# Attention stage: GpSimd makes the arguments of six of 32 steps, VectorE those of 26, ScalarE adds no query

### Which function is being tuned?

```python
def _L2_attn_ref(x, Wx, Wt, bt, Wa, ba):
    EPS = 1e-07
    k = x @ Wx
    q = x @ Wt
    h = jnp.tanh(q[:, :, None, :] + k[:, None, :, :] + bt)
    e = jnp.exp(jnp.einsum('bijq,qo->bij', h, Wa) + ba[0])
    s = jnp.sum(e, axis=-1, keepdims=True)
    a = e / (s + EPS)
    v = jnp.einsum('bij,bjd->bid', a, x)
    return v
...
    h = h + _L2_attn_ref(_layernorm(h, axis=-1), L2_attn_Wx, L2_attn_Wt, L2_attn_bt, L2_attn_Wa, L2_attn_ba)
    h = h + _L2_ffn_ref(_layernorm(h, axis=-1), L2_ffn_router_w, L2_ffn_w_gate, L2_ffn_w_up, L2_ffn_w_down)
```

### What was edited?

The steps whose arguments VectorE doesn't make are now six (3, 8, 12, 18, 23, 28) instead of four (8, 15, 17, 24). GpSimd makes them, with a tensor_scalar of two operations: the query is added, and the sum multiplied by 1.0. They go to the same buffers, and ScalarE takes all 32 tangents in place over 128x2048. GpSimd waits for a free buffer as VectorE does, signals a semaphore of its own (pooled), and does the roots of the norms at fixed places between its arguments.

```diff
@@ -2422,9 +2422,10 @@
     ones_in = sig("ones_in", 0)
     xt_ps, xt_sb, kq_ps, kq_sb, xa_kept = sig("xt_ps", 2), sig("xt_sb", 2), sig("kq_ps", 2), sig("kq_sb", 2), sig("xa_kept", 32)
 
-    BIASED = (8, 15, 17, 24)
-    args_before = lambda step: step - sum(b < step for b in BIASED)
-    arg, th, used = sig("arg", CS - len(BIASED)), sig("th", CS), sig("used", CS)
+    POOLED = (3, 8, 12, 18, 23, 28)
+    PROJ_ROOTS, ROUTE_ROOT = ((1, 2, 4), 3)
+    args_before = lambda step: step - sum(b < step for b in POOLED)
+    arg, pooled, th, used = sig("arg", CS - len(POOLED)), sig("pooled", len(POOLED)), sig("th", CS), sig("used", CS)
     ex, tr_ps, et, o_ps, den, ha_sb = sig("ex", 2), sig("tr_ps", 2), sig("et", 2), sig("o_ps", 1), sig("den", 2), sig("ha_sb", 2)
 
 
@@ -2519,19 +2520,31 @@
         @block.gpsimd
         def _(pool):
             nc.gpsimd.memset(XA[:, :, D:D + 1], 1.0).then_inc(ones_in.sem, 1)
-            for i in range(1, PAIRS):
-                norm.gpsimd(pool, i - 1)
+            def arguments(n, i, step):
+                if n * CS + step >= NBUF:
+                    pool.wait_ge(used.sem, used.at(n, step - NBUF + 1))
+                for cc in range(CG):
+                    last = nc.gpsimd.tensor_scalar(ARG(n, step)[:, cc, :], KU[:, i * T:(i + 1) * T], query(n, step, cc), 1.0, ALU.add, ALU.mult)
+                last.then_inc(pooled.sem, 1)
+
             for n in range(COUNT):
-                if n == COUNT - 1:
-                    norm_c.gpsimd(pool, 0)
-                norm2.gpsimd(pool, n)
+                if n and n % NC_ == 0:
+                    pool.wait_ge(kq_sb.sem, kq_sb.at(n // NC_ - 1, 2))
+                for k, step in enumerate(POOLED):
+                    if n == 0 and k in PROJ_ROOTS:
+                        norm.gpsimd(pool, PROJ_ROOTS.index(k))
+                    if n and k == ROUTE_ROOT:
+                        norm2.gpsimd(pool, n - 1)
+                    arguments(n, n // NC_, step)
+            norm_c.gpsimd(pool, 0)
+            norm2.gpsimd(pool, LAST)
             batch_gpsimd(pool)
             mixture_gpsimd(pool)
 
         @block.vector
         def _(dve):
             def arguments(n, i, step):
-                if step in BIASED:
+                if step in POOLED:
                     return
                 if n * CS + step >= NBUF:
                     dve.wait_ge(used.sem, used.at(n, step - NBUF + 1))
@@ -2714,15 +2727,11 @@
                     nc.scalar.activation(TH, GATE[:, :, :], ACT.Tanh, scale=0.5).then_inc(th_sb.sem, 1)
 
             def tanh(n, i, step):
-                if step in BIASED:
-                    if n * CS + step >= NBUF:
-                        act.wait_ge(used.sem, used.at(n, step - NBUF + 1))
-                    for cc in range(CG):
-                        last = nc.scalar.activation(ARG(n, step)[:, cc, :], KU[:, i * T:(i + 1) * T], ACT.Tanh, bias=query(n, step, cc))
+                if step in POOLED:
+                    act.wait_ge(pooled.sem, pooled.at(n, POOLED.index(step) + 1))
                 else:
                     act.wait_ge(arg.sem, arg.at(n, args_before(step) + 1))
-                    last = nc.scalar.activation(ARG(n, step), ARG(n, step), ACT.Tanh)
-                last.then_inc(th.sem, 1)
+                nc.scalar.activation(ARG(n, step), ARG(n, step), ACT.Tanh).then_inc(th.sem, 1)
 
             def project(i, step):
                 if step == 6:
```

### What does the profiler show before the change?

How to read it: one execution, slowest core, us unless ns; L and a number is a source line. 1 busy time by engine, 2 the same in 40 slices (tenths; PEclk the granted TensorE clock), 3 DMA queues, 4 the chain that set the end, 5 groups by cost and what they waited for, 6 DMA issues and landing times.

```text
span 2173.0 us, 31530 instructions
## 1 busy us (share of the span) xinstructions
PE 1809.0 (83%) x11836; PEld 943.3 (43%) x11836; DVE 1739.1 (80%) x4785; ACT 1300.7 (60%) x1355; POOL 302.5 (14%) x360
## 2 busy tenths in 40 slices
PE   6998998898766679999999999999999989764930
PEld 3565755676421124444344444344444464433620
DVE  3677558677777789999999999999999989893632
ACT  1222122232236999999999999999999821110410
POOL 6000012010343000000000000000000000056046
PEclk9899999897778999999999999999999999876965
DMA  5501000000001200000000000000000010012832
GB/s 157 206 1 40 1 18 12 4 1 1 1 0 38 74 1 1 1 1 1 1 1 1 1 1 1 1 1 1 1 1 1 1 78 1 0 71 68 230 98 76
DMA packets 45799, 64.97 MB, mean 30 GB/s; under 512 B 7744, under 2 KB 35920, under 8 KB 44880
## 3 DMA queue, kind: packets, MB, share of 16 engines
q1 hardware_dynamic: 39472, 48.25, 6.8%
q0 software_dynamic: 6176, 14.71, 2.4%
HBM read 37.77 MB, written 23.07 MB: 28 GB/s over the span
## 4 chain that ended last, share of the span: by engine, by line
ACT 46%; PE 8%; POOL 5%; issue 4%; DVE 4%; DMA 0%; POOLq 0%; DVEq 0%
ACT KM L2724 23%; ACT aa_args_and_rf_wgu L2724 12%; ACT KM L2721 5%; POOL KM L2069 3%; POOL queues L2043 3%; ACT ST L2714 2%; ACT aa_args_and_rf_wgu L2721 2%; PE bank L2360 2%; PE bank_pair L1914 1%; ACT t512a L2686 1%; PE bank L2351 1%; PE bank_pair L2372 1%; DVE big L1804 1%; PE bank L2829 1%; PE bank_pair L1923 0%
## 5 line engine op out<-in xcount | busy, mean ns | idle before, releaser
L2724 ACT ACTIVATE KM<-KM 128x2048 f32<-128x2048 f32 x299 | 582.5, 2060 | 8.0 <-DVE KM L2540 8.0
L2540 DVE TENSOR_SCALAR KM<-big 128x512 f32<-128x512 f32 x1196 | 489.6, 485 | 16.8 <-PE bank L2875 10.7
L2875 PE MATMUL bank<-KM,w_a_wa 128*32 128x512 f32 x2736 | 366.7, 611 | 69.0 <-ACT KM L2724 50.8
L204 POOL TENSOR_TENSOR nrstd<-nrstd,minus_half 128x4 f32<-128x4 f32 (+1 forms) x80 | 78.5, 1005 | 1629.2 <-DVE nrstd L181 1629.0
L2724 ACT ACTIVATE aa_args_and_rf_wgu<-aa_args_and_rf_wgu 128x2048 f32<-128x2048 f32 x149 | 298.7, 2061 | 1.5 <-DVE aa_args_and_rf_wgu L2540 1.5
L2540 DVE TENSOR_SCALAR aa_args_and_rf_wgu<-big 128x512 f32<-128x512 f32 x596 | 244.8, 485 | 1.3 <-PE bank L2875 0.8
L2875 PE MATMUL bank<-aa_args_and_rf_wgu,w_a_wa 128*32 128x512 f32 x1360 | 182.4, 612 | 29.5 <-ACT aa_args_and_rf_wgu L2724 21.0
L2829 PEld LDWEIGHTS bank<-rf_wd,ST 128*128 128x128 f32 x992 | 120.4, 191 | 98.2 <-issue 85.7
L2875 PEld LDWEIGHTS bank<-KM,w_a_wa 128*32 128x32 f32 x2736 | 55.3, 108 | 206.1 <-ACT KM L2724 107.8
L2846 PE MATMUL bank_pair<-XT,aa_args_and_rf_wgu 128*128 128x256 f32 x512 | 142.9, 403 | 1.0 <-DVE ST L2612 1.0
L2829 PE MATMUL bank<-rf_wd,ST 128*128 128x128 f32 x992 | 142.8, 287 | 0.4 <-DVE h L2627 0.3
(11 more groups left out here) (446 smaller groups left out, 2899.8 us busy)
## 6 DMA issues: line engine op xcount, KB each, us to landing
queues<-zeros SPq DMA_DIRECT2D x1, 8192.0 KB, 24.0
KM<-queues SPq DMA_DIRECT2D x32, 256.0 KB, 3.9
results<-KM SPq DMA_DIRECT2D x32, 256.0 KB, 3.9
aa_args_and_rf_wgu<-in_w SPq DMA_DIRECT2D x1, 4096.0 KB, 13.7
mf_tv<-in_task_W SPq DMA_DIRECT2D x1, 2048.0 KB, 9.3
la_v<-in_task_W SPq DMA_DIRECT2D x1, 2048.0 KB, 8.8
big<-XN SPq DMA_DIRECT2D x8, 256.0 KB, 2.6
aa_args_and_rf_wgu<-in_wgu SPq DMA_DIRECT2D x1, 2048.0 KB, 8.3
```

The costliest lines, as they stand in the source:

```text
L204: self.nc.gpsimd.tensor_tensor(self.m.nrstd[s][:, 0:self.tiles], self.m.nrstd[s][:, 0:self.tiles], self.m.minus_half[:, 0:self.tiles], ALU ...
L2540: last = nc.vector.tensor_scalar(ARG(n, step)[:, cc, :], KU[:, i * T:(i + 1) * T], q, None, ALU.add)
L2724: last = nc.scalar.activation(ARG(n, step), ARG(n, step), ACT.Tanh)
L2875: last = nc.tensor.matmul(m.bank[g][32 * cc:32 * cc + 32, :], w["a_wa"][:, 30 - 2 * k:62 - 2 * k], ARG(n, step)[:, cc, :], start=k == 0, s ...
```

### How fast was the old version?

| | |
|---|---|
| time, median of 3 (lowest, highest) | 2173.7 us (2173.5, 2176.3) |
| the profiled execution: time, span | 2174.78 us, 2173.0 us |
| mean granted TensorE clock | 0.922 |
| busy: TensorE, its weight loads | 1809.0 us (83%), 943.3 us (43%) |
| busy: VectorE | 1739.1 us (80%) |
| busy: ScalarE | 1300.7 us (60%) |
| busy: GpSimd | 302.5 us (14%) |

### What was expected?

ScalarE was taken to bound the attention stage: 2.6 us less per set, 41.6 us over 16 sets, of which 34 us were counted because TensorE is close, giving 2140 us, range 2128 to 2235.

### What happened to the run time?

The kernel now needs 0.64% more time.

The changed kernel took 2191.9 us against 2176.1 us for the kernel before, medians of nine executions each. The ratio is 1.0064, with a 95% interval of 1.0046 to 1.0083: slower by 0.6%; one execution of the changed kernel, 2686.6 us at a mean granted clock of 0.634, was in a slow state and is left out of the ratio. The profiled execution had a span of 2191.9 us (2173.0 before) and a mean granted TensorE clock of 0.912 (0.922 before).

A forecast was written before the change was run, and what follows sets the result against it.

The forecast's parts named there:

- ScalarE sets the pace, and whole steps take 2.6 us per set off it: Attention stage: ScalarE, busy all 260 us, saves 4 x 0.65 us per set, 41.6 us over 16 sets.
- TensorE close behind, so 34 of 41.6 us, 2140 us: Attention stage: TensorE keeps 61.4 us per set, below ScalarE's new 62.4 us, so only 34 us of gain counted.
- The discount: Attention stage: 34 us counted of the 41.6 us gain over 16 sets, because TensorE's load is close to ScalarE's.
- VectorE's load falls from 62.6 to 59.3 us per set: Attention stage: VectorE makes 26 steps instead of 28 at 1.67 us each, 3.3 us less per set.
- The prediction's likeliest case: Whole kernel: 2140 us, with GpSimd's 24 pieces per set made in time; chance of faster 0.52.
- one look: Attention stage: over half of a 0.87 us GpSimd power ran beside VectorE arguments that still took 1.67 us for four.
- The rival of the prediction: GpSimd and VectorE block each other at SBUF: 0.45 us per piece, set 5 us longer, near 2255 us; slower overall 0.42.

### Why the prediction missed: a gain of 2.2 us per set, and 3.7 us given back

The main cause: GpSimd's 24 pieces (operations on 128x512) hold VectorE up by about 5 us per set of 32 steps, more than the 3.2 us that the two steps taken from it are worth, and the delays fall together, so that TensorE waits and then, in most sets, loses its full clock. With the pieces replaced by a signal alone (GpSimd silent) and everything else as changed, the kernel took 2141.7 us and a set 63.16 us; with the pieces 2191.9 us and 66.82 us.

**ScalarE sets the pace, and whole steps take 2.6 us per set off it: right.** The prediction put the step with the query as bias at 4 x 0.65 us more than a whole one, and ScalarE's new load at 62.4 us per set. With GpSimd silent ScalarE is busy 62.89 of 63.16 us. The set was 65.36 us before, so 2.2 us of 2.6 came through.

**TensorE close behind, so 34 of 41.6 us, 2140 us: right for a kernel without the interference, the size by luck.** The discount was 0.5 us per set, a judgement and not worked out. With GpSimd silent 0.4 us per set was lost, more than half of it ScalarE's wait for TensorE (2.7 us over the 690 us from 960 to 1650 us, 0.25 us per set), and the kernel took 2141.7 us, TensorE busy 61.54 us per set.

**VectorE's load falls from 62.6 to 59.3 us per set: the step that failed.** It holds with GpSimd silent (59.81 us, against 63.01 before), but with the pieces the load is 64.99 us. The prediction's likeliest case gave the interference no time at all, on one look at a square root of two elements per partition, which ran beside VectorE's arguments without slowing them. A piece of 512 elements does slow them: four of VectorE's took 3.35 us in place of 1.67 us. That is 0.42 us per piece where they meet; over all 24 pieces the load rose by 5.2 us per set, 0.22 us each. The pieces added to the kernel before, into memory that nobody reads, raised VectorE's load by 5.4 us in the set read and the time from 2175.9 to 2218.2 us.

The Trainium skill (SBUF — State Buffer, section "Who interferes with whom") states that VectorE and GpSimd share a pair of ports, that a tensor_scalar on VectorE can use it in its fast mode, and that an instruction of VectorE with two inputs in SBUF meets a GpSimd instruction that reads SBUF. The trace agrees on which operations suffer: the arguments, the scaling L188 (344 to 566 ns) and the two-input L1707 (192 to 647 ns) do, the products with PSUM do not. It adds that the one who comes second blocks fully, for the whole instruction. The records show less than that: the four pieces of each engine that met took 3.47 us from the first start to the last end (1259.41 to 1262.88 us), where one after the other, at 2.69 and 1.67 us, they would take 4.36 us. The average of 0.22 us is about half of 0.42 us, as VectorE's work in PSUM isn't delayed and GpSimd often runs beside it.

**The rival of the prediction was the right mechanism, at a price that holds for about half of the pieces, and with a wrong bar.** The rival was that the two engines hold each other up; it took 0.24 us per piece as VectorE's slack, at the old pace of 65 us, and 0.45 us as the price, for about 2255 us. Where the engines meet the price was 0.42 us, but over all pieces 0.22 us, below that bar, yet the gain was gone: at the 62.4 us that the change aimed for, VectorE at 59.3 us has only 3.1 us to give, 0.13 us per piece. By a set with the full clock, 65.55 us, the delays without the clock take back 2.4 us per set, which leaves the changed kernel 0.2 us above before.

**A term that the prediction lacked: the clock.** What makes the changed kernel slower and not equal is the fall of TensorE's granted clock. In one set TensorE was idle for 1.88 us, its clock then went to its lower level (1.2 of 2.4 GHz) for some 4 us, and eight matmuls took 2.02 and not 1.16 us. Of the 13 sets read, four kept the full clock and took 64.9 to 65.6 us; nine lost it and took 66.7 to 68.2 us. The mean of all is 66.82 us, so the clock accounts for about 1.3 us per set (66.82 less 65.55). The work of the sets is the same: TensorE was busy 61.61 us in one with the full clock and 63.06 us in the next, without it.

**It was where the delay fell, not only how much.** With GpSimd silent and VectorE given 12 extra pieces per set of its own (busy 64.38 us, against 64.99 us in the changed kernel), spread evenly, the kernel took 2162.1 us, still 14 us less than before, with a clock of 1.00 and no wait of TensorE above 0.8 us. The same work moved to the steps where GpSimd held VectorE up gave 2185.4 us, waits of 1.7 to 1.9 us and the low clock in most sets; a set that kept the full clock took 65.10 us there, against 64.79 us spread evenly. Leaving out only GpSimd's pieces at steps 3, 23 and 28, the three before the product that TensorE waits for, gave 2147.5 us, 44 us less than the changed kernel; but that also lowers VectorE's load to 61.27 us, below ScalarE's 63.03 us, so it doesn't part the place from the amount.

What stays open: the last 6 us between the placed delay (2185.4 us) and the changed kernel (2191.9 us), and what decides whether a set keeps the clock. The length of the wait alone doesn't: in the changed kernel one wait of 2.08 us left the clock at 1.00, and one of 2.09 us was followed by 7 us with a mean of 0.55; with the placed delay, of two waits of 1.73 and 1.74 us the first left it at 1.00 and the second was followed by the fall.

### What carries over to other kernels?

Before work goes to an engine that shares a path to memory with a busy one, price the delay per piece against the busy engine's slack at the pace that you aim for, not at the present one; here 0.13 us per piece was to be had and 0.22 us was charged. Look where the delays meet: the same 12 extra pieces of VectorE cost 20 us spread evenly (2162.1 against 2141.7 us) and 44 us at the steps where GpSimd had held it up (2185.4 us), most of them shortly before a product that TensorE needs. And count the clock: here TensorE, busy over 61 of some 65 us, waited for nearly 2 us, and in most sets ran at the lower clock for 4 us or more behind it. Such a trace is best read set by set: sets of equal work and unequal length point to the clock.

### What did the runs show of the hardware?

- On GpSimd a tensor_scalar of 128x512 with an addition and a product with one took 682 ns at the least, the addition alone 1557 ns. The kernel with the addition alone took 2261.2 us, 69 us more than the changed one. The Trainium skill (GPSIMD Engine Reference, section "Engine selection") calls operations with one input roughly line-rate; beside the 524 ns of a memset of that size, that fits the form with two operations and not the other.
- GpSimd is held up as well: in the kernel with it silent (no pieces, a memset of one element per partition in their place), that memset took 0.10 us where VectorE made no arguments and 1.70 us where VectorE made seven pieces in a row.

```profile
1263.86 2.86 DVE L2552 TENSOR_SCALAR aa_args_and_rf_wgu<-big 128x512 f32<-128x512 f32 x7
...
1265.06 1.70 POOL L2527 MEMSET aa_tick<- 128x1 f32 x1 [9.54 <-PE bank L2883]
```

- The longest of GpSimd's pieces took 10.0 us, where the median of that group was 696 ns (10.5 us with the addition alone, median 1821 ns). In both it is the fifth piece of the run; its cause is open.
- The lower clock lasted from about 4 to about 7 us, and waits of TensorE of the same length (2.08 and 2.09 us) were followed by either level.
